# A Swin block on one core: q's bias copy cut in two, q moved to another PSUM bank

## What was changed

q's projection goes into bank 7 instead of bank 0, so it waits for the copy of the MLP's wide result (L629) out of that bank. q's copy on ScalarE becomes two instructions, of columns 0 to 213 and 214 to 399, each of which counts up the semaphore. The scores start after the first, and those of q's second half of windows, of heads 0 to 3, wait for the second. The one matmul pair at the start of the launch that used bank 7 (proj_offset) goes to bank 3, and a wait at the start is moved ahead with it.

```diff
-        QK = (0, 1, 6)
+        QK = (7, 1, 6)
...
-        PROJ_OFFSET = 7
+        PROJ_OFFSET = 3
+        Q_CUT = 4 * EVEN + WIDE - EVEN
...
                 wait(act, qk_done, 3, grp, 3)
-                act.activation(qA[:, 0:N], ps[:, QK[0], 0:N], ACT.Identity, bias=biasf[:, Q0:Q0 + 1])\
-                   .then_inc(qk_ready, 1)
+                for cols in (slice(0, Q_CUT), slice(Q_CUT, N)):
+                    act.activation(qA[:, cols], ps[:, QK[0], cols], ACT.Identity, bias=biasf[:, Q0:Q0 + 1])\
+                       .then_inc(qk_ready, 1)
...
                 for t in tiles:
+                    if t == 0:
+                        wait(pe, yT_ready, 2, i - 2, 2)
                     project(ps[:, QK[t], 0:N], zh1, zl1, wqkv, lambda w, part: w[:, part, 128 * t:128 * t + 128])\
                         .then_inc(qk_done, 1)
...
-                wait(pe, qk_ready, 2, i, 2)
+                wait(pe, qk_ready, 3, i, 2)
                 wait(pe, x2_done, 2, i - 1, 2)
                 for q, k, heads, row, col in ((qA, kA, (0, 1, 2, 3), 0, 0), (qB, kB, (4, 5), 64, PAIRS * TOK)):
                     for half in range(2):
+                        if half == 1 and q is qA:
+                            wait(pe, qk_ready, 3, i, 3)
                         for w in range(2):
...
             proj_offset()
             pe.wait_ge(pads_ready, 2)
+            pe.wait_ge(projb_ready, 1)
...
-                    pe.wait_ge(projb_ready, 1)
```

## The program it belongs to

```python
xn = layernorm(x, ln1_w, ln1_b)
xs = jnp.roll(xn, shift=(-3, -3), axis=(1, 2))
xw = windows_of_7x7(xs)                                  # (1024, 49, 192)
q, k, v = split_heads(xw @ qkv_w + qkv_b)                # 6 heads of 32
attn = softmax(einsum('bhqd,bhkd->bhqk', q, k) * 32 ** -0.5)
o = merge(einsum('bhqk,bhkd->bhqd', attn, v)) @ proj_w + proj_b
x = x + jnp.roll(unwindow(o), shift=(3, 3), axis=(1, 2))
h = gelu(layernorm(x, ln2_w, ln2_b) @ mlp_w1 + mlp_b1)   # exact gelu
x = x + (h @ mlp_w2 + mlp_b2)
```

## The kernel as it stood

| what | value |
|---|---|
| median of 3 runs | 3153.24 us |
| the profiled execution's own time | 3154.41 us |
| its span in the profile | 3152.6 us |
| TensorE matmul busy | 3103.1 us (98%) |
| TensorE weight load busy | 2689.8 us (85%) |
| VectorE busy | 2200.5 us (70%) |
| ScalarE busy | 1971.1 us (63%) |
| GpSimd busy | 696.8 us (22%) |
| granted TensorE clock, mean | 0.995 |
| chain that ended last: share of PE | 97% |
| L664, the six gelu copies of a body: count, busy us, mean ns | 768, 372.7, 563 |
| L603 and L605, the copies of k and q: mean ns | 594 and 595 |
| chain, three projections of a body (1506.82 to 1509.71) | 2.89 us |

### Profiler output for the unedited kernel

One profiled execution on the slowest core, in us unless ns is written; L12 is line 12 of the kernel. 1 busy time (PEld: TensorE's weight loads), 2 busy tenths in 40 slices (PEclk: granted clock), 3 DMA queues, 4 the chain that ended last, 5 costly groups with the idle time before them and its releaser, 6 DMA issues.

```text
span 3152.6 us, 112135 instructions
## 1 busy us (share of the span) xinstructions
PE 3103.1 (98%) x44212; PEld 2689.8 (85%) x44212; DVE 2200.5 (70%) x5902; ACT 1971.1 (63%) x3595; POOL 696.8 (22%) x782
## 2 busy tenths in 40 slices
PE   6999999999999999999999999999999999999998
PEld 5888888888888888888888888888888888888887
DVE  4677777677776776677767777767776777767774
ACT  3666666666666666666666666666666666666664
POOL 1222222222222222222222222222222222222220
PEclk8999999999999999999999999999999999999999
DMA  1001001000100010001001000100010001001100
GB/s 45 25 26 28 23 23 28 26 23 23 29 25 23 25 28 23 23 26 28 23 23 27 26 23 23 29 25 23 23 29 24 23 25 28 23 23 26 27 23 17
DMA packets 112145, 79.77 MB, mean 25 GB/s; under 512 B 10129, under 2 KB 111603, under 8 KB 112115
## 3 DMA queue, kind: packets, MB, share of 16 engines
q1 hardware_dynamic: 112114, 79.35, 9.6%
HBM read 40.78 MB, written 38.54 MB: 25 GB/s over the span
## 4 chain that ended last, share of the span: by engine, by line
PE 97%; issue 1%; POOL 0%; DVE 0%; ACT 0%; DMA 0%; SPq 0%; POOLq 0%; DVEq 0%; ACTq 0%
PE ps L741 34%; PE ps L808 17%; PE ps L744 15%; PE ps L817 9%; PE ps L778 5%; PE ps L840 5%; PE ps L860 4%; PE ps L704 3%; PE ps L712 2%; PE ps L825 2%; PE ps L828 1%; PE ps L714 1%; DMA xin<-in_x 0%; POOL xb L355 0%; DVE st L391 0%
## 5 line engine op out<-in xcount | busy, mean ns | idle before, releaser
L741 PE MATMUL ps<-zh,w 128*128 128x392 f32 x3072 | 708.6, 345 | 0.6 <-ACT zh L586 0.6
L808 PE MATMUL ps<-g,w 128*128 128x392 f32 x1536 | 586.2, 504 | 0.0
L741 PEld LDWEIGHTS ps<-zh,w 128*128 128x128 f32 x3072 | 537.2, 189 | 22.3 <-ACT zh L586 0.9
L741 PE MATMUL ps<-zh,wqkv 128*128 128x400 f32 x1536 | 418.9, 381 | 0.0
L808 PEld LDWEIGHTS ps<-g,w 128*128 128x128 f32 x1536 | 261.2, 190 | 143.7 <-issue 36.5
L664 ACT ACTIVATE g<-ps,biasf 128x392 f32<-128x392 f32 x768 | 372.7, 563 | 3.3 <-PE ps L741 3.3
L363 POOL TENSOR_TENSOR ve<-mv,eps 98x4 f32<-98x4 f32 x256 | 50.9, 199 | 1402.2 <-DVE mv L396 1402.2
L391 DVE BATCH_NORM_STATS2 st<-xin 98x6 f32<-98x192 f32 x512 | 145.8, 348 | 302.8 <-DMA xin<-in_x 302.8
L629 ACT ACTIVATE yT<-ps,b 128x392 f32<-128x392 f32 x128 | 75.1, 587 | 422.5 <-PE ps L808 422.5
L404 DVE TENSOR_SCALAR z<-x,mv,rs 98x192 f32<-98x192 f32 (+2 forms) x768 | 208.5, 345 | 186.7 <-POOL rs L365 186.7
L741 PEld LDWEIGHTS ps<-zh,wqkv 128*128 128x128 f32 x1536 | 290.9, 190 | 41.6
(11 more groups left out here) (92 smaller groups left out, 5779.1 us busy)
## 6 DMA issues: line engine op xcount, KB each, us to landing
xin<-in_x SPq DMA_DIRECT2D x128, 147.0 KB
out<-yo SPq DMA_DIRECT2D x128, 147.0 KB
xin<-in_x SPq DMA_DIRECT2D x128, 71.2 KB
out<-yo SPq DMA_DIRECT2D x128, 71.2 KB
xin<-in_x SPq DMA_DIRECT2D x128, 54.8 KB
out<-yo SPq DMA_DIRECT2D x128, 54.8 KB
xin<-in_x SPq DMA_DIRECT2D x128, 18.8 KB
out<-yo SPq DMA_DIRECT2D x128, 18.8 KB
```

Source lines behind the costliest of these rows:

```text
L741: last = pe.matmul(dst, cols(w, part), act_ if zh is zh2 else windows(act_, WIDE, EVEN), start=(n == 0), stop=(n == 4))
L808: last = pe.matmul(ps[:, Y[0], 0:M], w2[:, k, 0:A], g[:, k, :], start=(k == 0), stop=(k == KC - 1))
```

## Expected

The prediction took TensorE to bound the kernel everywhere, waiting briefly before the scores. From 3153.2 us it took 10 gained and added 2 for waits, giving 3145 us; predicted 3145.5 us, 8 in 10 between 3140.5 and 3153.5.

## On the chip

Change in run time: -0.31%.

The changed kernel takes 3144.09 us (median of 7 runs, 3141.35 to 3145.93) against 3154.01 us for the kernel before on the same chip (7 runs, 3152.17 to 3154.4): 9.9 us less. The ratio is 0.9969, with a 95% interval of 0.9958 to 0.9981, so it is faster by 0.31%.

What follows compares the result with a forecast made beforehand.

Steps and rivals of the forecast that it cites:

- The plain borders: Borders without the loop's jump (64): scores may start 0.18 us earlier, 0.09 to 0.17 us kept, say 10 us in all.
- The expected loss in front of the second half: Scores' second half can start 0.79 to 0.87 us after q's copy starts; the first half reaches it at 0.78.
- The jump borders: At the 62 borders with the loop's jump, the jump ends last, so an earlier q gives nothing.
- The two added waits a body: Two more waits per body in TensorE's queue cost some 0.02 us each time, an estimate, 2 us in all.
- The way feared to the other side: Wait amid the short score matmuls stops issue 0.15 us in each of 128 bodies: 3162 us; chance of slower 0.12.

## Afterwards

### Why the time came out as predicted, and where the reasons did not

3144.09 us was measured against 3145.5 us predicted. That the two lie so near is luck. The forecast was a gain of 10 us at the borders without the loop's jump, none at those with it, 2 us of cost for added waits and nothing for the start. Measured were about 6.7 us, 9.4 us, nothing that shows, and a loss of about 5.5 us: a gain of 9.4 us and a loss of 5.5 us, both without a term, largely covered each other, and the two smaller misses did the same.

**The main cause.** The scores wait at the end of every body for the last of ScalarE's copies, q's, and TensorE bounds the kernel (98% busy, 97% of the chain). Cutting the copy so that the first half of the scores starts after 214 of 400 columns shortens each body from 24.138 to 24.018 us. With q in its new bank, the early wait at the start in place and the copy in one piece the kernel took 3158.99 us, with the cut 3144.09 us: the earlier start of the scores is worth about 15 us. The change's other edit, a wait for the projected bias offset moved ahead of the first scores, takes a good third of that back: alone on the kernel before it cost 5.5 us (3159.05 against 3153.53 us, in single runs 2 to 7 us), and without it, the offset in bank 6, the changed kernel took 3138.49 us, 5.6 us less than the change. The worth of the cut can be had without these medians too: 0.12 us in each of 123 bodies of the traces is 14.8 us. 14.8 less 5.5 is 9.3 us, and 9.9 us was measured.

**The plain borders: right in sign, and at the low end in size.** The prediction let the scores start 0.18 us earlier at the 64 borders without the loop's jump, of which 0.09 to 0.17 us would be kept, 10 us in all. 0.10 us was (first load 0.55 us behind the copy's start, 0.65 before), and the wait that names q's copy fell from 19.3 to 12.6 us, 6.7 us less. The expected loss in front of the second half did not happen: the two parts overlap (0.75 us for both), at one such border q was whole at 1533.96 us, and the second half was due at about 1534.07 us (the first load at 1533.77, plus 0.30 for half of the loads). What was lost lies in front: the first part, from 1533.22 us, took 0.44 us and not 0.42, and the first load followed 0.11 us behind its end (1533.66 to 1533.77), where a whole copy was followed within 0.06 us. That TensorE's own transposes, still running by the trace, hold the load there is possible but was not tried.

**The jump borders: wrong.** The prediction took them to be bound by the jump, for two reasons: the profile puts their idle time down to issue, and their first load comes 0.14 us behind the copy's end rather than 0.06 us. So it gave them no gain. They gained 0.15 us each, 9.4 us in all (22.7 us of idle time before, 13.3 us in the kernel without the early wait). The 0.14 us is not time by which the jump ends later; it is a slower release behind the same copy. That distance was 0.14 us behind a copy of 0.59 us, 0.14 us behind a first part of 0.44 us and 0.13 us behind two parts of 0.75 us: whatever q's copy does, the first load goes with it. With the scores waiting for both parts, these borders lengthened by 0.15 us like the others and the kernel took 3178.35 us. The Trainium skill, page "Advanced Engine Details and Errata", section "Control Flow Timing", gives about 51 ns for a branch and 108 ns for a compare with a branch; by that, an estimate, the jump is shorter than the copy of 0.59 us, and the trace agrees, for there the scores wait for the copy and not for the jump. Why a release behind a jump takes 0.08 us more stays open.

**The start: missed altogether.** The change moves the wait for projbv, the projected bias offset, ahead of the first scores, and the prediction has no term for it. The rows to price it were in the trace of before: TensorE stood for 9.5 us waiting for projbv, which came at 39.65 us behind a load, with the first scores and the v projection already done from 27.10 us on. Moved ahead of them, the same wait ends at the same time (39.73 us) and the work that had hidden under it follows it. That work took about 3.5 us before (27.10 to 30.6) and 6.0 us now (40.19 to 46.17), at half the granted clock (1.00 from 27.0 to 30.6 us before, 0.50 from 40.19 to 46.17 us now), behind 12.0 us in which TensorE stood idle. Granted clock of the two kernels (us, PE busy, PEclk, DMA share, GB/s), first the change, then before:

```profile
30.00:38.00 8.00, 0.00 (x0) 0.54 0.20 17
38.00:46.00 8.00, 5.82 (x116) 0.50 0.37 106
46.00:54.00 8.00, 7.67 (x34) 0.50 0.14 43
54.00:62.00 8.00, 6.15 (x117) 0.50 0.01 3
62.00:70.00 8.00, 7.09 (x129) 0.83 0.01 2
```

```profile
30.00:38.00 8.00, 0.63 (x7) 0.82 0.18 16
38.00:46.00 8.00, 5.85 (x23) 0.50 0.37 105
46.00:54.00 8.00, 6.14 (x120) 0.61 0.16 45
54.00:62.00 8.00, 6.69 (x35) 0.79 0.01 2
62.00:70.00 8.00, 7.86 (x144) 1.00 0.01 2
```

Of its two levels, 1.2 and 2.4 GHz, the clock was at the lower one from the idle stretch until past 62 us after the change, and partly back at the upper one from 46 us on before. The Trainium skill, page "TensorE: Matmul & The Clock Gate", section "Part 1: The HAM clock gate", says that the throttled state is the default and that activity releases it; the rows agree, with 0.50 behind the idle wait. Before the change the clock was at 0.50 behind the idle wait too; what differs is the work that stood there. Without the early wait the changed kernel was granted 0.50 from 46 to 54 us and 0.56 from 54 to 62 us, so its clock came back late too, and yet its second group's scores began only 1.1 us later than before the change, where the change's began 6.0 us later. This points to the work put behind the wait as most of the loss, and to the late return of the clock as the smaller part; no run separates the two.

**The two added waits a body: too dear by 2 us.** The one stands ahead of q's projection, the other between the halves of the scores. Together they were given 0.02 us a body, an allowance that no run shows. The score loads take 0.73 us for 62 with and without the wait among them, and q in the new bank with its wait but one copy had bodies of 24.156 us, where the kernel before with only the early wait at the start added had 24.155 us. The idle time in front of the scores fell by 0.15 and 0.10 us in turn, 0.125 us on average, and a body by 0.12 us, which leaves next to nothing for the waits. The way feared to the other side, 0.15 us in each body for a wait among short matmuls, did not show.

**The sum by what was measured:** about 15 us from the loop, where 8 net were forecast, less about 5.5 us at the start, where nothing was.

### What to carry to other kernels

Where the engine that bounds the kernel waits at a border for the last of a row of copies, cut that copy at the point where its consumer's first half ends, give it a bank that the consumer does not write, and price the gain at every border where the consumer's start follows the copy, whatever releaser the profile names. To tell whether it follows, compare the distance from the copy's end to the start in kernels whose copy has another length. Where it stays the same, as 0.14, 0.14 and 0.13 us did here, the start follows the copy. And price each wait that moves in the same diff, also those that run once: a wait moved ahead of work that was hidden under it puts that work behind it, here at a granted clock of 0.50 where it had been 1.00.

### What was not expected of the hardware

- A release at a loop's jump took longer than one elsewhere behind the same copy: 0.13 to 0.14 us against 0.05 to 0.06 us, where the scores waited for all of the copy, and the trace labelled the wait as issue.
- A wait that was already met when its turn came cost nothing that the traces show, even among score loads that follow each other every 0.01 us.
- Behind 12 us of idle time at the start the granted clock was 0.50, and work that had taken 3.5 us at 1.00 took 6.0 us.
